# TensorE's step in an attention pipeline, put in another order

### Which function is being tuned?

```python
def _interact(x, wq, wv, wr):            # x: samples, 39 fields, 64; three times in a row
    b, f, e = x.shape
    d = e // H                            # H = 8 heads of 8
    q = jnp.einsum('bfe,oe->bfo', x, wq).reshape(b, f, H, d)
    v = jnp.einsum('bfe,oe->bfo', x, wv).reshape(b, f, H, d)
    scores = jnp.einsum('bihd,bjhd->bhij', q, q) / d ** 0.5
    attn = jax.nn.softmax(scores, axis=-1)
    out = jnp.einsum('bhij,bjhd->bihd', attn, v).reshape(b, f, e)
    return jax.nn.relu(out + jnp.einsum('bfe,oe->bfo', x, wr))
...
dnn_out = _dnn(all_input, dnn_w, dnn_b) @ dnn_out_w.T + dnn_out_b
att_out = _dnn(att.reshape(b, -1), att_dnn_w, att_dnn_b) @ att_dnn_out_w.T + att_dnn_out_b
return jax.nn.sigmoid(linear_out + dnn_out + att_out).squeeze()
```

### Which lines change?

TensorE's instructions of a step come in another order. Before: scores of b, shift of b-2, scores of b+1, shift of b-1, mixing. After: shift of b-2, scores of b, mixing, scores of b+1, shift of b-1. Projections, turns and values stay behind these. The instructions, their waits and the other engines' programs are the same.

```diff
                 for b in range(first_step, cut, 2):
                     if b == 0:
                         pe.wait_ge(consts_ready, 4)
+                    if 2 <= b < banks + 2:
+                        shift(b - 2)
                     if 0 <= b < banks:
                         scores(b)
-                    if 2 <= b < banks + 2:
-                        shift(b - 2)
-                    if 0 <= b and b + 1 < banks:
-                        scores(b + 1)
-                    if 2 <= b and b - 1 < banks:
-                        shift(b - 1)
                     due = range(mixed_before[b], mixed_before[b + 2])
                     if due:
                         pe.wait_ge(exp_done, due[-1] // HALF + 1)
...
                     if due:
                         last.then_inc(mix_done, len(due))
+                    if 0 <= b and b + 1 < banks:
+                        scores(b + 1)
+                    if 2 <= b and b - 1 < banks:
+                        shift(b - 1)
                     u = at(b, project_at)
```

### Where does the old version spend its time?

One profiled execution on the slowest core, in us unless ns is written; L12 is line 12 of the kernel. 1 busy time (PEld: TensorE's weight loads), 2 busy tenths in 40 slices (PEclk: granted clock), 3 DMA queues, 4 the chain that ended last, 5 costly groups with the idle time before them and its releaser, 6 DMA issues. The chain is left out here.

```text
span 582.0 us, 16969 instructions; the slowest of 8 cores (570.4 to 582.0 us)
## 1 busy us (share of the span) xinstructions
PE 497.7 (86%) x6988; PEld 437.5 (75%) x6988; DVE 388.2 (67%) x535; ACT 356.4 (61%) x594; POOL 262.0 (45%) x259
## 2 busy tenths in 40 slices
PE   0477887788797999999999999993798998999996
PEld 0366766677686878887888878782788998899995
DVE  4543585676676877777887878765986878444440
ACT  2444465556676778687878777765744359444443
POOL 5534575778464675766676676763220000000000
PEclk9997898989998999999999999996789999999999
DMA  6465455556564464656554444520099965682000
GB/s 128 66 112 102 95 124 129 112 113 145 112 149 105 102 155 113 142 124 126 143 118 122 101 116 93 121 72 19 18 303 369 237 150 220 212 331 91 2 0 1
DMA packets 88902, 74.08 MB, mean 127 GB/s; under 512 B 62663, under 2 KB 76744, under 8 KB 86840
## 3 DMA queue, kind: packets, MB, share of 16 engines
q1 hardware_dynamic: 79048, 58.93, 39.9%
q0 software_dynamic: 2384, 6.15, 5.5%
q10 hardware_dynamic: 7392, 7.91, 4.6%
HBM read 47.96 MB, written 8.07 MB: 96 GB/s over the span
## 5 line engine op out<-in xcount | busy, mean ns | idle before, releaser
L348 POOL TENSOR_TENSOR m_diag<-m,minus_diag 117x468 fp32r<-117x468 f32 x152 | 163.5, 1085 | 118.7 <-DVE m L673 116.7
L563 PE MATMUL psS<-q_heads,q_bd 128*117 128x156 f32 x1032 | 176.1, 307 | 16.3 <-ACT e_sb L731 8.4
L563 PEld LDWEIGHTS psS<-q_heads,q_bd 128*117 128x117 f32 x1032 | 155.1, 185 | 27.0 <-ACT e_sb L731 12.5
L673 DVE TENSOR_REDUCE m<-psS 117x12 f32<-117x468 f32 x172 | 106.6, 625 | 79.1 <-PE psS L563 74.0
L993 PE MATMUL ps<-xT,w_part 128*128 128x256 f32 x960 | 126.5, 292 | 15.3 <-DVE w_part L921 12.7
L993 PEld LDWEIGHTS ps<-xT,w_part 128*128 128x128 f32 x960 | 121.2, 197 | 20.8 <-DVE w_part L921 13.4
L731 ACT ACTIVATE e_sb<-psS 117x468 f32<-117x468 f32 x172 | 92.3, 564 | 60.2 <-PE psS L572 36.2
L572 PE MATMUL psS<-m_diag,ones_block 117*117 117x468 f32 x172 | 83.4, 485 | 8.6 <-POOL m_diag L348 8.0
L917 ACT ACTIVATE w_part<-w_ring 128x1280 fp32r<-128x1280 f32 x32 | 40.6, 1270 | 62.3 <-PE ps L993 54.1
L921 DVE TENSOR_TENSOR w_part<-w_ring,w_part 128x1280 fp32r<-128x1280 f32 x32 | 47.7, 1491 | 45.6 <-ACT w_part L917 45.3
L599 PEld LDWEIGHTS psO<-e_sb,v_sb 117*32 117x32 f32 x4128 | 48.1, 111 | 27.6 <-issue 25.1
(11 more groups left out here) (67 smaller groups left out, 407.2 us busy)
## 6 DMA issues: line engine op xcount, KB each, us to landing
q_heads<-q_rows SPq DMA_DIRECT2D x132, 78.0 KB
w_ring<-in_att_w SPq DMA_DIRECT2D x8, 1280.0 KB, 9.5
q_rows<-qr ACTq DMA_DIRECT2D x66, 117.0 KB
q_bd<-q_rows SPq DMA_DIRECT2D x99, 78.0 KB
w_ring<-in_dnn_w SPq DMA_DIRECT2D x6, 1280.0 KB, 15.7
o_dense<-o_back SPq DMA_DIRECT2D x186, 39.0 KB
w_ring<-in_dnn_w SPq DMA_DIRECT2D x10, 256.0 KB, 4.1
w_ring<-x SPq DMA_DIRECT2D x9, 234.0 KB
```

The costliest lines, as they stand in the source:

```text
L348: engine.tensor_tensor(m_diag[:, b % RING], m[:, b % RING, :].unsqueeze(2).to_broadcast([T, HEADS, F]), minus_diag[0:T, :].unsqueeze(1).to ...
L563: last = nc.tensor.matmul(psS[0:T, b % RING, j * HC:(j + 1) * HC], q_bd[u % Q_RING][:, hf, g].rearrange("p s f -> p (s f)"), q_heads[u % Q ...
L673: nc.vector.tensor_reduce(m[:, b % RING, :], psS[0:T, b % RING, 0:HALF * HC].rearrange("p (h f) -> p h f", h=HEADS), AX_X, ALU.max).then_i ...
```

### How fast was the old version?

| what | value |
|---|---|
| time, median of 3 runs | 583.65 us (581.98 to 586.91) |
| the profiled execution | 583.75 us, span of its slowest core 582.0 us |
| TensorE matmul busy | 497.7 us, 86% of the span |
| VectorE, ScalarE, GpSimd busy | 388.2, 356.4, 262.0 us |
| scores, L563 | 1032 matmuls, 176.1 us busy |
| shift, L572 | 172 matmuls, 83.4 us busy, 485 ns each |
| mixing, L599 | 4128 matmuls, 60.2 us busy |
| exponential, L731 | 172, 92.3 us busy, 564 ns each |
| maximum, L673 | 172, 106.6 us busy, 625 ns each |
| diagonal on GpSimd, L348 | 152, 163.5 us busy, 1085 ns each |

### What was expected?

The prediction took TensorE as the busiest engine through the attention stage, with only its idle time open to change: 583.65 - 6 (exponential waits) + 3 (even diagonals) = 580.65 us, predicted as 580.7 us, range 572 to 592.

### Faster or slower?

The edit cost 1.3% of the run time.

The kernel with the new order takes 591.59 us (median of 6 runs) against 582.88 us for the kernel before (also 6 runs): a ratio of 1.0134, 95% interval 1.0093 to 1.0174. In some executions of any of these kernels the cores of a die run slower at a lower granted clock, and every ratio here compares the others alone, so it is not quite the quotient of the medians. The profiled execution took 590.74 us, the span of its slowest core is 589.0 us.

What follows compares the result with a forecast made beforehand.

Steps and rivals of the forecast that it cites:

- Slower by over 1%: Outcome given chance 0.29; strongest way there: VectorE, late by transposes and additions, misses the room for most even banks' diagonals.
- these 16.4 us are what the order can give back: TensorE, 40 to 405 us: matmuls waited 8.4 us for exponentials before scores and 8.0 us for the diagonal before shifts.
- 6 us less and 3 us more: Attention stage: some 6 of 8.4 us of exponential waits go, 3 us of new waits for even diagonals come.
- Exponential waits of the scores: TensorE's scores waiting for exponentials, 40 to 405 us: some 6 of the 8.4 us were expected to go.
- The mixing's room for the odd bank's exponential: Odd banks' exponentials, 0.56 us, should meet the 1.44 us left before mixing, where 3.53 us were left before.
- 3 us of new waits: Even banks' shifts waiting for the diagonal, as room from scores to shift narrows from 3.53 to 2.09 us.
- The narrow room: Even banks have 2.09 us from scores to shift; the diagonal's chain of about 1.8 us just fits.
- The strongest way to the other side: VectorE misses the room on most even banks: 0.2 us on each of 86 steps, 17 us, less 6, gives 595 us.
- only its idle time can change: TensorE, busy 84.85 of 90 us between 220 and 310 us: no work added or removed, so busy time stays.

### Why was the prediction wrong?

Forecast was 580.7 us, 0.5% faster, with a range of 572 to 592 us. The kernel takes 591.59 us, 1.3% slower; the time lies just inside the upper edge of the range, the direction was wrong. "Slower by over 1%" had a chance of 0.29, for a reason that did not come about.

- **The main cause was not in the sum.** While GpSimd gathers embedding rows, up to about 140 us, TensorE's mixing on the cores of one die stands still beside the gathers, mostly for 0.4 to 0.6 us at a time, with nothing that it waits for. The old order has such stops too: they cost 10.1 us between banks 5 and 40, but the die with them took only 2.3 us longer for that stretch than the other (86.7 against 84.4 us), mainly since TensorE waited less for gathered rows and for the split of x. In the new order the stops cost 14.3 us, these waits give 8.0 us of it, and the die needs 92.0 us against 85.9 us. The die that gathers without stops lost nothing: it ends bank 40 at 137.5 us, in the old order at 138.1 us. With the new order in the steps up to b = 42 alone the kernel took 589.59 us, in those from 44 on alone 584.65 us (the kernel before beside them: 583.38 us); with the gathers replaced by plain loads the two orders took 575.00 and 576.14 us. The place of the mixing, between the scores of the two banks, is enough for it: with that half of the change alone the kernel took 588.36 us (the kernel before beside it: 582.08 us), with the same delay on the die that stops.

- **The failed step: "these 16.4 us are what the order can give back", from waits of one core over the whole attention stage.** From them the forecast took 6 us less and 3 us more. It took the stage for uniform and had no term for idle time that no other engine ends. The profile before had the sign: on the slowest core 4.7 us of the mixing's idle time between 36 and 145 us stood under "issue", and there was none after 145 us. Looking at a core of the other die would have shown none at all.

- **Exponential waits of the scores: right.** The forecast was that 6 of 8.4 us go; on the slowest cores they fell from 8.4 to 0.9 us.

- **The mixing's room for the odd bank's exponential: the step that failed in the rest of the stage.** The prediction set 0.56 us of work against 1.44 us of room and expected it to fit. ScalarE does other work in between, such as the spread of the values (three instructions, 1.84 us). From the end of an odd bank's shift to the end of its exponential it takes 0.72 us in the median, but over 1.47 us in a quarter of the banks and over 2.5 us in a tenth (eight cores, banks 20 to 160). So the mixing waits 6.0 us for exponentials from bank 40 on, where it waited none (mean of all cores), and this takes back the gain at the scores, whose waits for exponentials fell from 7.0 to 1.1 us there.

- **The shift of even banks: the forecast of 3 us of new waits was wrong in sign.** With mixing between the scores, from bank 40 on the waits of shifts for the diagonal fell from 6.1 to 2.1 us (mean of all cores). The narrow room was enough: the median from the end of the maximum to the shift is 1.6 us. The strongest way to the other side, 0.2 us on each of 86 steps, did not happen; the slowdown came another way. With the shift drawn forward alone, and the mixing at the end, these waits did grow, to 9.5 us, and the kernel took 589.37 us.

- **What is left from bank 40 on: about 2 us, against the step "only its idle time can change".** TensorE's idle time falls from 20.3 to 18.2 us there, but its busy time grows from 233.9 to 238.2 us, with the same instructions (mean of all cores). Whatever comes behind a mixing takes some 0.19 us longer than behind a shift (scores 1.00 against 0.81 us from end to end, median). Before, this was mostly a projection or the values, now it is the scores in every step; by itself that only changes places, but where no projection stands behind a step, two shifts now follow each other, some 16 times on a core, and the second takes 0.48 us where a shift behind scores adds 0.21 us. An estimate from these medians, 16 x 0.26 = 4.2 us, is about the whole growth.

The Trainium skill, in "DMA: Bandwidth & Descriptors", section "SWDGE vs HWDGE vs iDMA", says that GpSimd itself computes the descriptors of the DMAs that it issues, and that plain transfers belong on SyncE or ScalarE. The trace agrees as far as GpSimd's time goes: with the plain loads in the old order its busy time between banks 5 and 40 fell from 62.8 to 26.2 us.

Still open: why only one die stops, and what holds TensorE's instructions up. Which die it is may be fixed for a chip and not drawn anew for each execution, going by the spans: in all six executions of the kernel after, die 0 was the longer one, by 7.2 to 11.8 us; in all four with the new order up to b = 42 alone it was die 1, by 4.3 to 10.9 us; and the two kernels with one half of the change each, which ran on another chip than that one, have their stops on die 0. No run here puts it to the test. Open is also why the mixing between the scores meets 20 stops on a core (80 on four) up to bank 40 and at the end of the step only 14 (56), or 11 (44) in another kernel with the old order there. That GpSimd's next diagonal and gathers wait for the odd scores behind a stopped mixing fits the later start of the last gather (139 to 148 us on the die that stops, 133 to 136 us on the other), but was not separated from other reasons.

### What carries over to other kernels?

Before adding up waits over a stage, split it where its neighbours change (here at the last gather), and read the same rows on a core of each die: idle time under "issue" on one die alone is no wait that a new order can fill. A stretch of very short matmuls beside GpSimd's gathers is the place where it shows; keep it off the path to the next maximum (here the kernel took 1.2% longer when it moved in front of the odd bank's scores), or issue the loads from another engine where they need no indices. And give a consumer that is moved forward the producer's late quarter as room, not its mean duration.

### What did the runs show of the hardware?

- In each of the six executions profiled with the gathers the cores of one die had stops of TensorE in the mixing (44 to 81 on its four cores), those of the other next to none (at most 2): die 1 in the kernel before and in both kernels that change the order part of the way, die 0 in the kernel after and in the two kernels with one half of the change each. Between banks 5 and 40 the mean granted clocks of the dies after were 0.963 and 0.968, with the new order up to b = 42 alone 0.971 and 0.972, so the clock makes neither the 6.1 us by which the die with stops ends bank 40 later than the one with stops before the change, nor the 4.8 us between the two dies of the other kernel.
- In the kernel after 74 of the 80 stops on die 0 lie inside a mixing, not at its start, and 50 at its 41st to 48th matmul. Scores beside the same gathers stop seldom (8 times).
- The stops begin up to 1.4 us after the start of a gather instruction, which itself takes about 1.0 us, and end up to 1.8 us after it. The Trainium skill, in "Perfetto Trace Analysis", section "Summary: the profiler window per engine type", says that the window of a GpSimd DMA ends when its descriptors are made and leaves out the moving of the data. So the stops reach past that window. But in 51 of the 80 stops no packet of the gathers' queue (q0) was on its way, so a stop needs no rows on the move, and in 65 no packet of the instruction queue q8; what holds TensorE up stays open.
